# Layer norms of an audio tower: where their statistics are taken, and which engine normalises and copies

## The chip, the cores and the metric

The kernel runs on one core of a Trainium2 chip. A core has five engines, each with its own instruction queue: TensorE (PE, matrix products and transposes), VectorE (DVE), ScalarE (ACT), GpSimd (POOL) and SyncE (SP, which here issues most DMAs). They meet only through semaphores. The metric is the device time of one execution in microseconds; of several runs the median is given.

## What is computed

The reference is a tower of four blocks over 16 sequences of 250 tokens with 256 channels. The parts that matter here:

```python
def _layernorm(x, axis=-1, eps=1e-05):
    m = jnp.mean(x, axis=axis, keepdims=True)
    v = jnp.var(x, axis=axis, keepdims=True)
    return (x - m) / jnp.sqrt(v + eps)

h = _L0_tok_ref(x, ...)                           # token patches
h = h + _L0_attn_ref(_layernorm(h), ...)          # Taylor-expanded linear attention, rms gain
h = h + _L0_ffn_ref(_layernorm(h), ...)           # one of 8 experts
h = h + _L1_attn_ref(_layernorm(h), ...)          # recurrent time mix
h = h + _L1_ffn_ref(_layernorm(h), ...)           # quantised gated MLP
h = h + _L2_attn_ref(_layernorm(h), ...)          # softmax attention, 16 heads
h = h + _L2_ffn_ref(_layernorm(h), ...)           # shared expert and 4 of 16 experts
h = h + _L3_attn_ref(_layernorm(h), ...)          # second norm with gain and shift, long convolution
h = h + _L3_ffn_ref(_layernorm(h), ...)           # two of the experts
```

All values are float32 at the kernel's boundary; every layer begins with a norm of the residual stream h over its 256 channels.

## The kernel before

h stays in SBUF for the whole program as 125 partitions x 32 tiles x 256 channels: a tile is 125 tokens, a sequence is two tiles, a unit (`UT = 4` tiles, 500 tokens) is the grain of the norms, and there are `NU = 8` units. The list `LAYERS` sets the order: token_patches, taylor_attention, top1_experts, recurrent_mix, quantised_mlp, softmax_attention, grouped_experts, long_convolution, top2_experts. A layer is a `with Layer(...)` that takes buffers and semaphores; on leaving it GpSimd clears its semaphores. Inside, each engine has a block with its instructions in a written order, and `nc.Block()` ends when all engines have.

`layer_norm` (L135 to L270) is called seven times, under the names a0ln (before the Taylor attention, with an rms gain), f0ln and f3ln (before the routed experts, with a copy `keep` of the normalised rows for gathering), m1ln (before the recurrent mix; `rows`: it also adds the experts' output, which arrives in eight DMAs, to h), f1ln (quantised MLP), a2ln and f2ln. It produces xT, h normalised with channels on the partitions: two halves of 128 channels x 4000 tokens. Its engines work by units, in loops of two:

- VectorE: four bn_stats (L184), four bn_aggr (L188), variance plus epsilon (L190, with the rms L194), and then normalises the four tiles of the *previous* unit (L206), as `(h - mean) * rstd`, into one of two buffers xn. So unit u+1 is measured while unit u waits for its power.
- GpSimd: variance to the power -0.5 (L237), four columns at a time; with `keep` also the copy of xn (L240).
- TensorE: eight transposes of 125x128 (L252) into one of two PSUM buffers `turned`.
- ScalarE: copies both halves of `turned` to xT (L265 with the gain, L268 without).

`Steps.then` makes an engine wait for its own instruction's result before it goes on. After f1ln one reduction takes the largest absolute value of all of xT (L2432), from which `make_scales` makes the quantiser's scale.

`token_norm` (L2108 to L2183, a3ln) stands ahead of the long convolution and needs no transposes: VectorE measures a unit, GpSimd makes rate and bias (L2174, L2175), ScalarE writes `u` by an Identity with bias and scale (L2182), and VectorE then multiplies by a gain and adds a shift that a DMA loads (L2158, L2159). VectorE waits for that load ahead of the first unit.

The stages that write h for the last time before the next norm do so on VectorE: token patches a unit at a time from PSUM (L457), Taylor attention and softmax attention two tiles per sequence, in the turn of the next sequence (L2083, L1780), the recurrent mix likewise (L3313), the quantised MLP in its last loop (L2669), the grouped experts tile by tile for each of 16 experts (L779, a loop over pairs of experts), and the long convolution four tiles at a time (L2292). The routed experts write rows to DRAM, which m1ln adds.

Of the kernel before, what the change touches and what calls it, by code (L numbers as in the profile page):

```python
# [69 lines left out]
class Core:  # L70


    def __init__(self, nc, ctx, dram, out):
        self.nc, self.ctx, self.dram, self.out, self.rows = nc, ctx, dram, out, None
        self.h = ctx.enter_context(nc.sbuf_tensor("h", [TT, NT, C], F32))
        shapes = {"KR": (TT, KC * C), "KR2": (TT, KC * C), "KI": (TT, KC * C)}
# [42 lines left out]

def constants(core):  # L120

    nc, ident = core.nc, core.ident
    with Layer(core, "const") as L:
        filled = L.sem("filled")
        with nc.Block() as block:

# [8 lines left out]
def layer_norm(core, name, xT, rms_gain=None, keep=None, beside=None, rows=None):  # L135

# [3 lines left out]
    nc, h, ident = core.nc, core.h, core.ident  # L140
    with Layer(core, name) as L:
        stats = L.sb("stats", [TT, 2, UT, 6])
        moments = L.sb("moments", [TT, 2, UT, 2])
        eps_var = L.sb("eps_var", [TT, 2, UT])
        power = L.sb("power", [TT, UT])
        rstd = L.sb("rstd", [TT, 2, UT])
        xn = L.sb("xn", [TT, 2, UT, C])
        turned = [L.ps(f"turned{s}", [P, KC, BANK]) for s in range(2)]
        steps = L.sem("steps")
        power_set = L.sem("power_set")  # L150
        var_ready = L.sem("var_ready")
        rstd_ready = L.sem("rstd_ready")
        xn_ready = L.sem("xn_ready")
        xn_free = L.sem("xn_free")
        out_ready = L.sem("out_ready")
        kept = L.sem("kept")
        rms = rms_gain is not None
        if rows is not None:
            got = L.sb("got", [TT, NT, C])
            arrived = [L.sem(f"arrived{u}") for u in range(NU)]  # L160

        with nc.Block() as block:
# [11 lines left out]
            def _(dve):  # L174
                st = Steps(dve, steps)
                nc.vector.memset(power[:], -0.5).then_inc(power_set, 1)

                def measure(u, s):
                    if rows is not None:
                        mine = h[:, u * UT:(u + 1) * UT, :]  # L180
                        dve.wait_ge(arrived[u], 16)
                        st.then(nc.vector.tensor_tensor(mine, got[:, u * UT:(u + 1) * UT, :], mine, ALU.add))
                    for t in range(UT):
                        ins = nc.vector.bn_stats(stats[:, s, t, :], h[:, ds(u * UT + t, 1), :])  # L184
                    st.then(ins)
                    dve.nop(nofuse=True)
                    for t in range(UT):
                        ins = nc.vector.bn_aggr(moments[:, s, t, :], stats[:, s, t, :])  # L188
# [1919 lines left out]
def token_norm(core, name, u, gain, shift, load, loaded, n_loaded):  # L2108
# [8 lines left out]
    with Layer(core, name) as L:  # L2117
# [14 lines left out]
        with nc.Block() as block:  # L2132
# [6 lines left out]
            def _(dve):  # L2139
# [22 lines left out]
                for i in range(NU + 2):  # L2162
                    if i < NU:
                        measure(i)
# [1316 lines left out]
```

## Time and profile before

| | before |
|---|---|
| runs (us) | 3679.83, 3694.68, 3704.40; median 3694.68 |
| profiled execution | 3689.06, its span 3687.3 |
| mean granted clock of TensorE | 0.900 of full speed |
| TensorE busy | 3021.2 (82%), 20288 instructions |
| VectorE busy | 1800.9 (49%), 3160 |
| ScalarE busy | 1312.0 (36%), 2160 |
| GpSimd busy | 923.6 (25%), 997 |
| costliest line | L779, VectorE, weighted add of the grouped experts: 212.4, idle before it 288.2 |

The span is the stretch from the first to the last recorded instruction of one execution. Busy shares are averages over stages with different limits: an engine can be idle for most of the span and still set the pace of one stage. Idle time is put down to the instruction that ended it.

### The profile page before, as it was taken

How to read it: one execution, taken by the hardware profiler on the slowest of the kernel's cores; microseconds unless marked ns; L12 is line 12 of the kernel's file. 1: busy time of each engine (PE TensorE's matmuls, PEld its weight loads, DVE VectorE, ACT ScalarE, POOL GpSimd, SP SyncE). 2: the span in 40 equal slices, each digit the busy share in tenths (PEclk: the TensorE clock that was granted, in tenths of full speed). 3: DMA queues.
4: the chain of work that ended last, by engine and by line, in shares of the span. 5: the costliest groups of instructions: out<-in, count | busy, mean ns of one | idle time of the engine just before them, and what ended most of it. 6: DMA issues, size and time to landing. Idle time of an engine off the chain costs nothing. (4 is left out here: it accounts for less than half of the span.)

```text
span 3687.3 us, 60454 instructions
## 1 busy us (share of the span) xinstructions
PE 3021.2 (82%) x20288; PEld 2139.6 (58%) x20289; DVE 1800.9 (49%) x3160; ACT 1312.0 (36%) x2160; POOL 923.6 (25%) x997
## 2 busy tenths in 40 slices
PE   7789565588989758788799987899997764899997
PEld 4566254366666533347566654566664332799997
DVE  3243433478888655873455546344445655111111
ACT  2145222245445325751244332333333100343342
POOL 0010144456566310000222211200000540233332
PEclk9889677789999869999799997999998877899999
DMA  1000144100000000000000000000000011766666
GB/s 55 31 1 0 56 144 139 35 2 2 2 2 2 1 26 0 0 0 14 1 0 0 0 0 12 6 9 9 11 9 26 0 53 70 234 179 183 184 176 157
DMA packets 67705, 168.68 MB, mean 46 GB/s; under 512 B 11107, under 2 KB 42454, under 8 KB 57243
## 3 DMA queue, kind: packets, MB, share of 16 engines
q1 hardware_dynamic: 50301, 138.16, 11.2%
q0 software_dynamic: 17280, 28.85, 4.2%
q8 instruction: 80, 1.31, 0.2%
q14 instruction: 44, 0.36, 0.0%
HBM read 137.02 MB, written 34.06 MB: 46 GB/s over the span
## 5 line engine op out<-in xcount | busy, mean ns | idle before, releaser
L779 DVE SCALAR_TENSOR_TENSOR h<-f2ex_y_ps,f_sel,h 125x256 f32 x512 | 212.4, 477 | 288.2 <-PE f2ex_y_ps L737 287.9
L1295 PE MATMUL f3ex_hid_ps<-f3ex_xT,f3ex_w_now 128*128 128x128 f32 x2240 | 266.9, 278 | 17.1 <-DMA f3ex_w<-in_f_w_dram 16.5
L1295 PEld LDWEIGHTS f3ex_hid_ps<-f3ex_xT,f3ex_w_now 128*128 128x128 f32 x2240 | 266.3, 195 | 21.2 <-issue 17.7
L1307 PE MATMUL f3ex_y_ps<-f3ex_w,f3ex_hidT 128*128 x1120 | 253.2, 379 | 0.0
L725 PE MATMUL f2ex_hid_ps<-f_xT,f2ex_w 128*128 x512 | 227.0, 586 | 9.0 <-DMA f2ex_w<-in_f_w_dram 9.0
L737 PE MATMUL f2ex_y_ps<-f2ex_w,f2ex_hid 128*125 128x256 f32 x1024 | 231.5, 379 | 0.0
L737 PEld LDWEIGHTS f2ex_y_ps<-f2ex_w,f2ex_hid 128*125 128x125 f32 x1024 | 191.9, 187 | 55.0 <-ACT f2ex_hid L762 29.2
L1307 PEld LDWEIGHTS f3ex_y_ps<-f3ex_w,f3ex_hidT 128*128 128x128 f32 x1120 | 207.4, 190 | 25.3
L1379 ACT ACTIVATE f3ex_hidT<-f3ex_hid_ps,f_b 128x128 f32<-128x128 f32 x560 | 156.3, 375 | 172.5 <-PE f3ex_hid_ps L1295 172.1
L3265 DVE COPY_PREDICATED m_a<-m_inside,m_a_ps 128x1024 f32<-128x1024 int32 x128 | 193.8, 1578 | 37.2 <-PE m_a_ps L3044 37.2
L1273 POOL DMA_INDIRECT f_y_rows<-f3ex_y,f_target x70 | 111.0, 1586 | 331.7 <-DVE f3ex_y L1354 328.8
L1752 DVE TENSOR_REDUCE a_top<-a_s_ps 125x4 f32<-125x1000 f32 x128 | 147.7, 1196 | 61.7 <-PE a_s_ps L1534 61.7
L1379 ACT ACT_TABLE_LOAD x55 | 70.6, 1283 | 301.0 <-PE f3ex_hid_ps L1295 215.1
L760 ACT ACTIVATE f2ex_relu<-f2ex_hid_ps 128x500 f32<-128x500 f32 x128 | 75.2, 587 | 284.9 <-PE f2ex_hid_ps L725 284.9
L725 PEld LDWEIGHTS f2ex_hid_ps<-f_xT,f2ex_w 128*128 128x128 f32 x512 | 98.0, 192 | 101.9 <-issue 98.5
L1336 DVE COPY f3ex_xT<-f3ex_xT_ps 128x256 f32<-128x256 f32 x70 | 29.7, 425 | 226.9 <-PE f3ex_xT_ps L1285 226.9
L3044 PE MATMUL m_a_ps<-m_rm,m_ks 32*128 32x128 f32 x3072 | 120.9, 290 | 17.8 <-DVE m_a L3265 9.6
L1351 DVE TENSOR_TENSOR f3ex_y_raw<-f3ex_y_ps,f_b 128x256 f32<-128x256 f32 x70 | 29.7, 424 | 216.4 <-PE f3ex_y_ps L1307 216.4
L3044 PEld LDWEIGHTS m_a_ps<-m_rm,m_ks 32*128 32x128 f32 x3072 | 102.2, 191 | 49.5 <-issue 24.9
L2174 POOL TENSOR_TENSOR a3ln_rstd<-a3ln_both_var,a3ln_power 125x4 f32<-125x4 f32 x8 | 13.5, 1688 | 467.2 <-DVE a3ln_both_var L2152 467.2
L2829 POOL TENSOR_TENSOR m_ks<-m_ks,m_spans 128x256 f32<-128x256 f32 x96 | 64.5, 672 | 198.5 <-PE m_a_ps L3044 197.2
L2831 POOL TENSOR_TENSOR m_rm<-m_rm,m_spans 128x512 f32<-128x512 f32 x96 | 110.0, 1146 | 0.0
(580 smaller groups left out, 6386.6 us busy)
## 6 DMA issues: line engine op xcount, KB each, us to landing
f3ex_w_now<-in_f_w_dram SPq DMA_DIRECT2D x70, 1024.0 KB, 5.3
f0ex_w_now<-in_f_w_dram SPq DMA_DIRECT2D x40, 256.0 KB, 3.1
f3ex_w<-in_f_w_dram SPq DMA_DIRECT2D x1, 8192.0 KB, 28.3
f2ex_w<-in_f_w_dram SPq DMA_DIRECT2D x32, 128.0 KB, 2.1
f_x_rows<-f0p_keep SPq DMA_DIRECT2D x1, 4000.0 KB
m1ln_got<-f_y_rows SPq DMA_DIRECT2D x8, 500.0 KB
f_y_rows<-h SPq DMA_DIRECT2D x1, 4000.0 KB
f_x_rows<-f3p_keep SPq DMA_DIRECT2D x1, 4000.0 KB
```

Of the source, the lines that this page charges most:

```text
L725: ins = nc.tensor.matmul(hid_ps[q % 2][:, 0:UNIT], w1_sb[s][:, k, m * P:(m + 1) * P], xT[:, k, ds((i * 2 + u) * UNIT, UNIT)], start=(k == ...
L737: ins = nc.tensor.matmul(y, hid[:, q % 2, t * TT:(t + 1) * TT], w2_sb[s][:, m, :], start=(m == 0 and t % 2 == 0), stop=(m == tiles - 1), s ...
L760: nc.scalar.activation(relu[:, q % 2, :], hid_ps[q % 2][:, 0:UNIT], ACT.Relu).then_inc(relued, 1)
L779: ins = nc.vector.scalar_tensor_tensor(out=mine, in0=y, scalar=weight, in1=mine, op0=ALU.mult, op1=ALU.add)
L1273: pool.indirect_dma_start(y_rows, at, y[:, i % DEEP, :], None, compute_op=ALU.add).then_inc(stored[i % DEEP], 16)
L1295: ins = nc.tensor.matmul(hid_ps[at % 2][m // PER][:, m % PER, :], w1_now[:, at % W1_DEEP, k * F + m * P:k * F + (m + 1) * P], xT[:, at % 2 ...
L1307: ins = nc.tensor.matmul(y_ps[s][:], hidT[:, s, m, :], w2_sb[:, ds(e, 1), m * C:(m + 1) * C].rearrange("p a f -> p (a f)"), start=(m == 0) ...
L1379: ins = nc.scalar.activation(hidT[:, s, m, :], hid_ps[s][c][:, j, :], ACT.Gelu, bias=b1_sb[:, ds(e, 1), m:m + 1].rearrange("p a b -> p (a ...
L1752: V.tensor_reduce(top[:, g % 2, :, 2 * j:2 * j + 2, HD * (1 - g % 2)].rearrange("p a m -> p m a"), s_ps[0:HALF, 2 * j:2 * j + 2, :, 0:SEQ] ...
L2831: G.tensor_tensor(later, later, over[:, :, 0:1].unsqueeze(1).broadcast_to([P, 2, count, span]), ALU.mult).then_inc(level_ready, 1)
L3044: ins = nc.tensor.matmul(a_ps[:, m, at:at + HALF], ks[rows, s, c, mine], right, start=True, stop=True, skip_group_check=True)
L3265: V.copy_predicated(out, keep, got).then_inc(a_dve, 1)
```

## The change

Two tensors live for the whole program: `core.stats`, the bn_stats of each of the 32 tiles, and `core.power`, filled with -0.5 once. A helper `tile_stats` issues bn_stats for given tiles. Each stage that writes h for the last time calls it right behind that write (after waiting for the write's own semaphore): token patches and quantised MLP per unit, long convolution per four tiles, grouped experts for the last expert only (whose turn is taken out of the loop), softmax and Taylor attention two tiles per sequence, the recurrent mix two tiles of the sequence before the last one collected, behind the fourth take of a turn, and for the last two sequences at the end.

In the norms without `rows` VectorE only aggregates: unit 0 first, then units 1 to 7 in one go, with minus the mean beside it; GpSimd raises 125x4 and then 125x28 columns to the power and multiplies the bias. Of each unit VectorE normalises two tiles and ScalarE the other two; of each transposed unit VectorE copies the first half of the channels to xT and ScalarE the second. Loops are written out. `keep` is copied by GpSimd after the powers. m1ln keeps its statistics, by units; there ScalarE normalises all four tiles and makes both copies. f1ln's largest values are taken per unit (`peak`) and the single reduction is gone. In `token_norm` statistics are gone, aggregation is in the same two groups and stands ahead of the wait for the load, and gain and shift follow. A norm has ten semaphores where it had eight.

```diff
+def tile_stats(core, tiles):
+    nc = core.nc
+    for t in tiles:
+        if isinstance(t, int):
+            nc.vector.bn_stats(core.stats[:, t, :], core.h[:, t, :])
+        else:
+            nc.vector.bn_stats(core.stats[:, ds(t, 1), :].rearrange("p a n -> p (a n)"), core.h[:, ds(t, 1), :].rearrange("p a c -> p (a c)"))
...
+                nc.vector.memset(core.power[:], -0.5)
...
+    FIRST = 0 if rows is not None else 2
+    GROUPS = [(u, u + 1) for u in range(NU)] if rows is not None else [(0, 1), (1, NU)]
+    group_of = [next(g for g, (a, b) in enumerate(GROUPS) if a <= u < b) for u in range(NU)]
...
+                def measure(g):
                     if rows is not None:
...
+                        mine = h[:, tiles(g), :]
+                        dve.wait_ge(arrived[g], 16)
+                        st.then(V.tensor_tensor(mine, got[:, tiles(g), :], mine, ALU.add))
+                        for t in range(tiles(g).start, tiles(g).stop):
+                            ins = V.bn_stats(core.stats[:, t, :], h[:, t, :])
+                        st.then(ins)
+                        dve.nop(nofuse=True)
+                    for t in range(tiles(g).start, tiles(g).stop):
+                        ins = V.bn_aggr(moments[:, t, :], core.stats[:, t, :])
                     st.then(ins)
...
+                    V.tensor_scalar(bias[:, tiles(g)], moments[:, tiles(g), 0], -1.0, None, ALU.mult)
+                    ins = V.tensor_scalar(eps_var[:, tiles(g)], moments[:, tiles(g), 1], LN_EPS, None, ALU.add)
                     if rms:
                         st.then(ins)
...
+                        ins = V.scalar_tensor_tensor(out=eps_var[:, tiles(g)], in0=eps_var[:, tiles(g)], scalar=1e-24 / C,
+                                                     in1=moments[:, tiles(g), 1], op0=ALU.mult, op1=ALU.max)
                     ins.then_inc(var_ready, 1)
...
+                def normalise(u):
+                    dve.wait_ge(rate_ready, group_of[u] + 1)
+                    if u >= 2:
                         dve.nop(nofuse=True)
...
+                        dve.wait_ge(made, u - 1)
+                        if keep is not None:
+                            dve.nop(nofuse=True)
+                            dve.wait_ge(kept, u - 1)
+                    for t in range(FIRST):
+                        at = u * UT + t
+                        ins = V.tensor_scalar(xn[:, u % 2, t, :], h[:, at, :], moments[:, at, 0:1], rstd[:, at:at + 1],
+                                              ALU.subtract, ALU.mult)
+                    ins.then_inc(dve_normed, 1)
...
+                def take(u):
+                    dve.wait_ge(made, u + 1)
+                    if rms:
+                        ins = V.tensor_scalar(xT[:, 0, unit(u)], turned[u % 2][:, 0, 0:UNIT], rms_gain[:, 0:1], None, ALU.mult)
+                    else:
+                        ins = V.tensor_copy(xT[:, 0, unit(u)], turned[u % 2][:, 0, 0:UNIT])
+                    ins.then_inc(dve_out, 1)
+                    if peak is not None:
+                        dve.wait_ge(dve_out, u + 1)
+                        dve.nop(nofuse=True)
+                        dve.wait_ge(act_out, u + 1)
+                        V.tensor_reduce(peak[:, u:u + 1], xT[:, :, unit(u)], AX.XY, ALU.max, apply_absolute_value=True)
...
+                    measure(0)
+                    measure(1)
+                    for u in range(NU):
+                        normalise(u)
+                        if u >= 1:
+                            take(u - 1)
+                    take(NU - 1)
...
+                for g in range(len(GROUPS)):
+                    pool.wait_ge(var_ready, g + 1)
+                    st.then(G.tensor_tensor(rstd[:, tiles(g)], eps_var[:, tiles(g)], core.power[:, tiles(g)], ALU.pow))
+                    G.tensor_tensor(bias[:, tiles(g)], bias[:, tiles(g)], rstd[:, tiles(g)], ALU.mult).then_inc(rate_ready, 1)
                 if keep is not None:
...
+                    for u in range(NU):
+                        pool.wait_ge(dve_normed, u + 1)
+                        pool.nop(nofuse=True)
+                        pool.wait_ge(act_normed, u + 1)
+                        G.tensor_copy(keep[:, u * UT:(u + 1) * UT, :], xn[:, u % 2, :, :]).then_inc(kept, 1)
...
+                for u in range(NU):
+                    if FIRST:
+                        pe.wait_ge(dve_normed, u + 1)
+                        pe.nop(nofuse=True)
+                    pe.wait_ge(act_normed, u + 1)
+                    if u >= 2:
+                        pe.nop(nofuse=True)
+                        pe.wait_ge(act_out, u - 1)
+                        if FIRST:
+                            pe.nop(nofuse=True)
+                            pe.wait_ge(dve_out, u - 1)
...
+                    for t in range(FIRST, UT):
+                        at = u * UT + t
+                        ins = A.activation(xn[:, u % 2, t, :], h[:, at, :], ACT.Identity, bias=bias[:, at:at + 1], scale=rstd[:, at:at + 1])
+                    ins.then_inc(act_normed, 1)
...
+                    for k in range(1 if FIRST else 0, KC):
...
                 def tokens(u):
                     dve.wait_ge(y_ready, u + 1)
                     V.tensor_copy(h[:, u * UT:(u + 1) * UT, :], y_ps[u % 2][:].rearrange("p a (b c) -> p (a b) c", c=C)).then_inc(y_free, 1)
+                    dve.wait_ge(y_free, u + 1)
+                    dve.nop(nofuse=True)
+                    tile_stats(core, range(u * UT, (u + 1) * UT))
...
+                            if last:
+                                dve.wait_ge(y_free, e * NU + i * 2 + u + 3)
+                                dve.nop(nofuse=True)
+                                tile_stats(core, [(i * 2 + u) * UT + t for t in range(UT)])
+                with dve.Fori(0, n_experts // slots - 1) as pair:
+                    for s in range(slots):
+                        expert(pair * slots + s, s, pair)
+                for s in range(slots):
+                    expert(n_experts - slots + s, s, n_experts // slots - 1, last=(s == slots - 1))
...
                     V.tensor_tensor(mine, side_ps[0:HALF, :, :], mine, ALU.add).then_inc(y_added, 1)
+                    dve.wait_ge(y_added, b + 1)
+                    dve.nop(nofuse=True)
+                    tile_stats(core, [b * 2 - 2, b * 2 - 1])
...
+        GROUPS = [slice(0, UT), slice(UT, NT)]
...
+                for g in GROUPS:
+                    measure(g)
                 dve.wait_ge(loaded, n_loaded)
-                for i in range(NU + 2):
-                    if i < NU:
-                        measure(i)
-                    if i >= 2:
-                        gained(i - 2)
+                for i in range(NU):
+                    gained(i)
...
+            layer_norm(core, "f1ln", xT, beside=load, peak=x_max)
             with nc.Block() as block:
                 @block.vector
                 def _(dve):
                     nc.vector.memset(rounder[:], ROUND)
                     nc.vector.memset(unrounder[:], -ROUND)
-                    nc.vector.reduce_max(x_max[:].rearrange("p (k u) -> p k u", k=KC),
-                                         xT[:].rearrange("p k (u n) -> p k u n", u=NU), AX.X, apply_absolute_value=True)
...
+                def measure(b):
+                    dve.wait_ge(added, b)
+                    dve.nop(nofuse=True)
+                    tile_stats(core, [b * 2 - 2, b * 2 - 1])
                 def turn(b, s, last=False):
                     for n in range(N):
                         if n < MASKED:
                             take_pairs(b, s, n)
                         if n == 0 and b > 0:
                             collect(b)
+                        if n == 3 and b > 1:
+                            measure(b - 1)
...
+                measure(SEQS - 1)
                 inverse(SEQS)
                 scale(SEQS, 1)
                 add(SEQS)
+                measure(SEQS)
```

The lines taken out of `layer_norm` are those of the kernel above. The two hunks in Taylor attention and long convolution are like the one in softmax attention, with two and four tiles.

## Rows read from the trace of the kernel before

**Rows 1.** The page: busy us, share of the span and instructions of each engine.
```profile
PE 3021.2 (82%) x20288; PEld 2139.6 (58%) x20289; DVE 1800.9 (49%) x3160; ACT 1312.0 (36%) x2160; POOL 923.6 (25%) x997
```
**Rows 2.** Instructions of L265, L268: duration ns min/median/max, first and last start us, forms.
```profile
L265 ACT ACTIVATE a_xT<-a0ln_turned,a_gamma x16: 669/674/678, 184.2 to 207.7; 128x500 f32 x16
...
L268 ACT ACTIVATE f0p_xT<-f0ln_turned x16: 581/584/587, 394.4 to 421.3; 128x500 f32 x16
...
L268 ACT ACTIVATE f1x_xT<-f1ln_turned x16: 581/584/589, 1304.3 to 1326.5; 128x500 f32 x16
L268 ACT ACTIVATE a_xT<-a2ln_turned x16: 581/584/590, 1748.6 to 1771.1; 128x500 f32 x16
L268 ACT ACTIVATE f_xT<-f2ln_turned x16: 581/585/588, 2225.4 to 2247.6; 128x500 f32 x16
L268 ACT ACTIVATE f3p_xT<-f3ln_turned x16: 581/585/588, 3013.5 to 3040.5; 128x500 f32 x16
```
**Rows 3.** Timeline of f1ln: start, us, engine, line, operation, [idle before <-releaser].
```profile
1296.28 0.43 DVE L184 BATCH_NORM_STATS2 f1ln_stats<-h 125x6 f32<-125x256 f32 x1 [3.55 <-PEq L96]
...
1302.25 1.93 PE L252 MATMUL f1ln_turned<-ident,f1ln_xn 125*128 125x125 f32 x8 [10.25 <-DVE f1ln_xn L206]
...
1303.61 0.38 DVE L188 BATCH_NORM_AGGREGATE f1ln_moments<-f1ln_stats 125x2 f32<-125x6 f32 x4
...
1304.11 1.38 DVE L206 TENSOR_SCALAR f1ln_xn<-h,f1ln_moments,f1ln_rstd 125x256 f32 x4
...
1305.41 1.40 DVE L184 BATCH_NORM_STATS2 f1ln_stats<-h 125x6 f32 x4
...
1328.50 8.48 DVE L2432 TENSOR_REDUCE f_x_max<-f1x_xT 128x16 f32<-128x8000 f32 x1
```
**Rows 4.** Stretches: length, busy of PE, PEld, DVE, ACT, POOL, PEclk, DMA share, GB/s.
```profile
1298.50:1327.10 28.60, 15.17 (x64) 12.45 (x64) 23.84 (x95) 8.53 (x16) 9.32 (x8) 0.50 0.17 72
...
210.00:225.00 15.00, 12.33 (x100) 9.59 (x104) 2.79 (x7) 5.50 (x10) 2.94 (x5) 0.83 0.01 1
```
**Rows 5.** GpSimd's instructions of L237, L2174 and L2175, columns as rows 2.
```profile
L237 POOL TENSOR_TENSOR f0ln_rstd<-f0ln_eps_var,f0ln_power x8: 1006/1007/1008, 388.7 to 416.2; 125x4 f32<-125x4 f32 x8
...
L2174 POOL TENSOR_TENSOR a3ln_rstd<-a3ln_both_var,a3ln_power x8: 1007/1912/1913, 2845.6 to 2872.0; 125x4 f32<-125x4 f32 x8
...
L2175 POOL TENSOR_TENSOR a3ln_bias<-a3ln_less,a3ln_rstd x8: 200/372/375, 2846.7 to 2874.0; 125x4 f32<-125x4 f32 x8
```
**Rows 6.** Timeline of f0ln: a copy of a unit to `keep`.
```profile
392.50 1.04 POOL L240 COPY f0p_keep<-f0ln_xn 125x1024 f32 x1 [2.82 <-DVE f0ln_xn L206]
```
**Rows 7.** Timeline of m1ln: the add of a unit's arrived rows.
```profile
657.98 1.23 DVE L182 TENSOR_TENSOR h<-m1ln_got,h 125x1024 f32<-125x1024 f32 x1 [0.44 <-DMA m1ln_got<-f_y_rows]
```
**Rows 8.** Timeline of a3ln.
```profile
2843.30 1.40 DVE L2145 BATCH_NORM_STATS2 a3ln_stats<-h 125x6 f32<-125x256 f32 x4 [6.71 <-DMA a_skip<-in_a_skip_dram]
...
2852.08 2.08 ACT L2182 ACTIVATE a_u<-h,a3ln_bias,a3ln_rstd 125x256 f32<-125x256 f32 x4 [1.07 <-POOL a3ln_bias L2175]
...
2877.84 1.22 DVE L2159 TENSOR_TENSOR a_u<-a_u,a_shift 125x1024 f32<-125x1024 f32 x1
```
**Rows 9.** Timelines of the stages that write h: what waits where.
```profile
156.56 3.37 PE L400 MATMUL tok_prep_ps<-tok_K,tok_F 125*125 125x256 f32 x8 [2.66 <-DVEq L517]
...
287.96 0.16 DVE L2064 COPY a_v_sum<-a_o_ps 128x2 f32<-128x2 f32 x1 [1.24 <-PE a_o_ps L1941]
...
1015.59 0.86 DVE L3240 SCALAR_TENSOR_TENSOR m_mixed<-m_side,m_mf,m_xx 128x250 f32<-128x250 f32 x2 [1.42 <-PE m_side L2869]
...
2003.27 1.20 DVE L1752 TENSOR_REDUCE a_top<-a_s_ps 125x4 f32<-125x1000 f32 x1 [0.16 <-PE a_s_ps L1534]
...
2005.06 0.48 PE L1551 MATMUL a_s_ps<-a_q,a_k 32*125 32x250 f32 x2
...
2825.25 3.32 DVE L779 SCALAR_TENSOR_TENSOR h<-f2ex_y_ps,f_sel,h 125x256 f32 x8 [3.48 <-PE f2ex_y_ps L737]
...
2930.49 1.27 POOL L2316 TENSOR_TENSOR a_Y<-a_prod 125x512 f32<-125x512 f32 x1 [5.47 <-PE a_y_ps L2253]
```

More of the change, by code:

```diff
@@ L233, in _ @@
-                with pool.Fori(0, NU // 2) as i:
-                    for s in range(2):
-                        u = i * 2 + s
-                        pool.wait_ge(var_ready, u + 1)
-                        nc.gpsimd.tensor_tensor(rstd[:, s, :], eps_var[:, s, :], power[:], ALU.pow).then_inc(rstd_ready, 1)
-                        if keep is not None:
-                            pool.wait_ge(xn_ready, u + 1)
-                            nc.gpsimd.tensor_copy(keep[:, ds(u * UT, UT), :], xn[:, s, :, :]).then_inc(kept, 1)
+                st = Steps(pool, pool_steps)
@@ new lines, in take @@
+                def take(u):
+                    act.wait_ge(made, u + 1)
+                    for k in range(1 if FIRST else 0, KC):
+                        if rms:
+                            ins = A.activation(xT[:, k, unit(u)], turned[u % 2][:, k, 0:UNIT], ACT.Copy, scale=rms_gain[:, k:k + 1])
+                        else:
+                            ins = A.activation(xT[:, k, unit(u)], turned[u % 2][:, k, 0:UNIT], ACT.Copy)
+                    ins.then_inc(act_out, 1)
+                for u in range(NU):
+                    normalise(u)
+                    if u >= 1:
+                        take(u - 1)
@@ L767, in _, with expert @@
                 dve.sem_inc(y_free, 2)
-                def expert(e, s, turn):
+                def expert(e, s, turn, last=False):
                     with dve.Fori(0, NU // 2) as i:
@@ L2170, in _ @@
                 st = Steps(pool, pool_steps)
-                pool.wait_ge(power_set, 1)
-                for i in range(NU):
-                    pool.wait_ge(var_ready, i + 1)
-                    st.then(nc.gpsimd.tensor_tensor(rstd[:, unit(i)], both_var[:, unit(i)], power[:], ALU.pow))
-                    nc.gpsimd.tensor_tensor(bias[:, unit(i)], less[:, unit(i)], rstd[:, unit(i)], ALU.mult).then_inc(rate_ready, 1)
+                for n, g in enumerate(GROUPS):
+                    pool.wait_ge(var_ready, n + 1)
+                    st.then(nc.gpsimd.tensor_tensor(rstd[:, g], both_var[:, g], core.power[:, g], ALU.pow))
+                    nc.gpsimd.tensor_tensor(bias[:, g], less[:, g], rstd[:, g], ALU.mult).then_inc(rate_ready, 1)
             @block.scalar
```

149 lines of the change are left out of this document (53 added, 96 removed).

## The prediction

> **What bounds the kernel now.** I read the page first: TensorE is busy 82% of the span, VectorE 49%, ScalarE 36%, GpSimd 25% [rows 1]. That is an average over nine stages with different limits, so I looked for the stages that the change shortens, the norms, and asked what sets their pace. The rows of one line's instructions by tile [rows 2] give each norm's first and last copy to xT: 23.5 us apart in a0ln, 26.9 in f0ln, 22.2 in f1ln, 22.5 in a2ln, 22.2 in f2ln, 27.0 in f3ln. Nothing of the next stage can read a finished xT before that last copy, so a norm's length is on the path. The timeline of f1ln [rows 3] shows what fills it. From the first bn_stats (1296.28) to the first copy (1304.3 [rows 2]) it is a lead of 8.0; to the last copy's end (1326.5 + 0.58) it is 30.8. A unit costs VectorE 1.40 of statistics, 0.38 of aggregation and 1.38 of normalising, 3.2 with the small ones, and that is the pitch: the transposes wait for xn (10.25 idle before the first ones). The table by stretch [rows 4] confirms it: of 28.60 us VectorE is busy 23.84, TensorE 15.17, ScalarE 8.53. f1ln adds a gap of 1.4 and a reduction of 8.48 over all of xT. In f0ln and f3ln the pitch is longer because GpSimd's pow (1.01) and copy to `keep` (1.04) are in turn with VectorE [rows 5, 6].
>
> With the same lead and 0.6 for the last copy, the lengths are a0ln 32.2, f0ln 35.5, f1ln 30.8, a2ln 31.1, f2ln 30.8, f3ln 35.6. In m1ln the rows of y arrive by DMA and set the pace: its add waits for the arrival, not for an engine [rows 7]. a3ln makes no xT; VectorE idles 6.71 until a load lands at 2843.30 and its last instruction ends at 2877.84 + 1.22 = 2879.06, 42.5 after the idle began at 2836.6 [rows 8].
>
> **The change inside a norm.** Removed are 32 bn_stats (1.40 per unit) and half of the normalising on VectorE, and half of the copies on ScalarE; ScalarE gains two Identity passes per unit (four take 2.08 [rows 8], so two 1.05), VectorE one copy from PSUM. I count from the first VectorE instruction:
> - Unit 0: four aggregations (0.38), two small instructions, pow 1.01, the new mult 0.20 [rows 3, 5] and hand-overs: its rate is there at about 2.1.
> - Units 1 to 7 are one group: 28 aggregations at 0.38/4 each are 2.65, so the variances are there at 3.5. Then GpSimd raises 125x28 to a power in one instruction, call it P, and multiplies: rate at 3.95 + P.
> - Unit 1 normalised by both engines: 1.3 later. Then the loop. The two xn buffers let a normalise of unit u begin when the transposes of u-2 have ended, and ScalarE first copies unit u-2: hop 0.12, copy 0.55, two Identity 1.10, hop 0.13, transposes 1.93 are 3.83 for two units, a pitch of 1.92. Busy times per unit are below it: TensorE 1.7, ScalarE 1.65, VectorE 1.4. Seven units 13.4, last copy 0.7.
>
> The norm ends at 19.4 + P. **P is the largest unknown.** No row has a pow wider than four columns. Bounds from the rows: 125x4 pow 1.01 against 0.20 for a mult of the same shape [rows 5]. If the extra 0.81 is paid once an instruction, P is 1.1; if it is arithmetic paid per column, P is 0.20 + 7 x 0.81 = 5.9. I take the second: the plain mult shows that issuing a GpSimd instruction is at most 0.20, and no row shows a set-up that only pow would have. The 125x4 pow of a3ln has a median of 1.91 beside VectorE's two-operand passes [rows 5], which says that the price can also stretch; that is not in the sum, as VectorE does few such passes in the new norms.
>
> [...]
>
> Gains with P = 5.9 (end at 25.3): a0ln 32.2 - 25.3 = 6.9, f0ln 10.2, a2ln 5.8, f2ln 5.5, f3ln 10.3. f1ln has a reduction per unit instead of the one of 8.48, so 1.06 more on VectorE, which makes it the bound at about 2.65 a unit: 25.3 + 7 x 0.73 + 1.1 = 31.5 against 30.8 + 8.5, gain 7.8. a3ln: `gained` costs 2.45 a unit (two passes of 1.22 [rows 8]) and becomes the bound; it starts at 2844.8 after the load, has all rates at 2846.5 and waits once for ScalarE's next 2.08; end about 2867, gain 11.8. m1ln: the pace stays that of the DMA, but after the last arrival ScalarE normalises four tiles (2.08 instead of VectorE's 1.38) and a mult is added: loss 1.2. Sum 57.1. With P = 1.1 each of the six plain norms and a3ln end earlier: 88.8.
>
> The new keep copies on GpSimd (1.04 each [rows 6]) run after both pows, against a pitch of 1.92; they are hidden unless P grows past the point where they pile up behind it, which costs at most one copy, 1.0. ScalarE's Identity needs no further table: a3ln's start 1.07 behind the rate's hand-over [rows 8].
>
> **The statistics moved into the stages.** Each place adds four bn_stats (1.40 [rows 3]) or two (0.70) and a wait for VectorE's own write, which I put at 0.1 to 0.15. What hides them:
> - Token patches: the next unit's prepared product waits for VectorE's queue (2.66 idle, released by it [rows 9]) once, +1.5; the last unit's statistics follow the last write, +1.5.
> - Taylor: VectorE idles 1.24 for TensorE in a turn [rows 9] against 0.85 added; tail 0.85 and 0.5 for the last turn, in which that cover is half gone. Without it, 15 x 0.85 = 13.
> - Recurrent: VectorE idles 1.42 waiting for TensorE in a turn [rows 9], against 0.85 added; tail 0.85. If that cover is elsewhere in the turn than the statistics, 15 turns x 0.85 = 13.
> - Quantised MLP: tail only, 1.5.
> - Softmax: behind the h write VectorE's queue holds the row maxima; the first ends at 2003.27 + 1.20 = 2004.47 and the product at 2005.06 needs its buffer [rows 9]: slack 0.53 against 0.75 to 1.0 of delay, so 0.2 to 0.4 in 15 turns, about 4, and 0.85 at the tail.
> - Grouped experts, last expert only: VectorE is busy 3.32 for two units and idle 3.48 before them [rows 9], 1.74 a unit against 1.5; tail 1.5.
> - Long convolution: the reader of the product waits 5.47 for TensorE [rows 9], so a shift of 1.5 on VectorE is hidden; tail 1.5.
>
> Sum 14.5. No DMA is added or moved. Behind f0ln and f3ln the stores and the router's loads are issued by SP as before; they may start some 10 earlier.
>
> **Sum.** 57.1 - 14.5 = 43 at P = 5.9; 74 at P = 1.1. Two smaller terms of opposite sign: a unit now changes engine more often (two normalisers, two copiers, 0.1 to 0.2 each unit: 7 x 6 x 0.2 = 8 at most), and the clock. In the norms the granted clock is 0.50, the lower level (1.2 GHz), with TensorE busy 53%; it was 0.83 over 210 to 225, where TensorE was busy 82% [rows 4]. With transposes in 1.7 of every 1.92 it may be granted 2.4 GHz within a norm; then the transposes halve and ScalarE's 1.65 becomes the pitch: 7 x 6 x 0.27 = 11 more gained. The Trainium skill, TensorE: Matmul & The Clock Gate, section What's actually happening, calls the throttled state the default and says that activity releases it; by that the clock case is the likely one, and the sum would be 11 better. I let the two cancel but lean a little to the clock: 47 less.
>
> The profiled execution took 3689.06, its span is 3687.3, the median of the three runs is 3694.68; all terms come from that one execution, 0.15% under the median, so I take them off the median: 3694.7 - 47 = **3648 us**.
>
> **Rivals.**
> - *The wide pow is nearly free or the clock rises in all norms.* P at 1.1 would give 74, 3620; P = 5.9 with the clock 54, 3641. For it: TensorE's density. Against: the per-column reading of the pow. Taken as "under 3632": 0.2.
> - *The gain is mostly eaten.* The chain normalise, transpose, copy, normalise has four hand-overs per two units; at a pitch of 2.4 rather than 1.92 six norms lose 7 x 6 x 0.5 = 20, and recurrent mix exposes 13: 43 - 33 = 10, 3685. For it: a hop of 0.12 (transposes' end at 1302.25 + 1.93, copy at 1304.3 [rows 2, 3]) is that of one wait, and now two to four stand before the transposes. Against: the busy times per unit leave 0.2 to 0.5 of room. Within 1%: 0.28.
> - *Slower, one mechanism:* the statistics are exposed where they moved to. All of them cost 32 x 7 x 0.35 = 78, with some 110 waits at 0.1 another 11: 89. In the norms they were on the path too, but there the gain is 57 as worked out; if VectorE's queue is in fact the pace of recurrent, softmax, grouped and taylor, the time is 3694.7 - 57 + 89 = 3727. It decides from 57 exposed on, four times what I count. Against: the idle rows [rows 9]. 0.05.
>
> **How the numbers follow.** My forecast (3632 to 3658) has 0.47, the better case 0.20, the eaten gain 0.28, slower 0.05. About 1%, 37 us, is what a measurement of this kernel can tell from no change; faster by more than that needs 3657.7 or less: 0.67, within 0.28, slower 0.05. The range goes from P at its lower bound with some of the clock's gain (3610) to most of the gain eaten (3682).
>
> **What would show it.** The rows of the wide pow: near 6 us or near 1. The distance from first to last copy in f1x, f_xT and a_xT: 13 to 16 against 22.2 to 22.5. The granted clock over those stretches: 0.50 or above. The reduction at f1: eight of about 1.06, none of 8.48. Softmax turns 0.2 to 0.4 longer; recurrent turns unchanged; grouped's last expert as the others. It is wrong if the pitch of the norms stays above 2.5, if the statistics show as idle of TensorE in recurrent mix, or if ScalarE shows table loads in the norms.

## The result

The changed kernel takes 3651.04 us (median of four runs, 3645.76 to 3653.84) against 3693.86 for the kernel before; the ratio is 0.9885, with a 95% interval of 0.985 to 0.992. The forecast was 3648. The profiled execution has a span of 3652.1 (3687.3 before), so 35.2 us are to be accounted for by the two traces; the medians differ by 42.8. The forecast sum, 43 (47 with the lean to the clock), agrees, but its terms do not, and that is the subject here. All times below are in microseconds unless marked ns.

The page of the changed kernel answers to [rows 1]: VectorE lost 114 instructions, ScalarE gained 80, and TensorE's work is the same.

```profile
PE 3019.9 (83%) x20288; PEld 2134.3 (58%) x20289; DVE 1786.6 (49%) x3046; ACT 1348.6 (37%) x2240; POOL 901.2 (25%) x969
```

The next rows are the changed kernel's instructions by line (duration ns min/median/max, first and last start us, forms): the two powers (L259), the copies to xT (L310), the transposes (L283) and the largest values (L239).

```profile
L259 POOL TENSOR_TENSOR f2ln_rstd<-f2ln_eps_var,power x2: 1025/2961/4897, 2202.4 to 2204.5; 125x4 f32<-125x4 f32 x1, 125x28 f32<-125x28 f32 x1
...
L310 ACT ACTIVATE f1x_xT<-f1ln_turned x8: 564/587/587, 1302.9 to 1320.3; 128x500 f32<-128x500 f32 x8
...
L310 ACT ACTIVATE f_xT<-f2ln_turned x8: 562/570/588, 2210.8 to 2221.7; 128x500 f32<-128x500 f32 x8
...
L283 PE MATMUL f1ln_turned<-ident,f1ln_xn x64: 415/415/467, 1297.4 to 1319.9; 125*128 125x125 f32 x64
...
L283 PE MATMUL f2ln_turned<-ident,f2ln_xn x64: 270/271/467, 2205.2 to 2221.4; 125*128 125x125 f32 x64
...
L239 DVE TENSOR_REDUCE f_x_max<-f1x_xT x8: 1194/1194/1196, 1303.5 to 1321.1; 128x1 f32<-128x1000 f32 x8
```

In f2ln the first and last copies are 10.9 apart, 22.2 before [rows 2]: a pitch (the time from one unit to the next) of 1.56, under the 1.92 of the sum. The transposes say why: their median is 271 ns in f2ln and 415 in f1ln. The timeline of f2ln shows the stretch ahead of that (start, us, engine, line, operation, [idle before <-releaser]).

```profile
2201.65 0.38 DVE L204 BATCH_NORM_AGGREGATE f2ln_moments<-stats 125x2 f32<-125x6 f32 x4 [2.54 <-PEq L98]
...
2202.21 1.95 DVE L204 BATCH_NORM_AGGREGATE f2ln_moments<-stats 125x2 f32<-125x6 f32 x28
...
2204.53 4.90 POOL L259 TENSOR_TENSOR f2ln_rstd<-f2ln_eps_var,power 125x28 f32<-125x28 f32 x1 [0.84 <-DVE f2ln_eps_var L207]
...
2209.78 1.09 ACT L301 ACTIVATE f2ln_xn<-h,f2ln_bias,f2ln_rstd 125x256 f32<-125x256 f32 x2 [4.97 <-POOL f2ln_bias L260]
2209.78 0.73 DVE L224 TENSOR_SCALAR f2ln_xn<-h,f2ln_moments,f2ln_rstd 125x256 f32<-125x256 f32 x2 [4.69 <-POOL f2ln_bias L260]
```

The wide power takes 4.90, and ScalarE and VectorE stand idle for it, 4.97 and 4.69. Over stretches of f2ln behind the power, of f2ln up to it and of f1ln (length, busy of PE, PEld, DVE, ACT, POOL, PEclk, DMA share, GB/s) the granted clock differs:

```profile
2209.70:2222.40 12.70, 8.66 (x56) 7.33 (x56) 9.94 (x22) 11.04 (x22) 0.05 (x1) 0.83 0.00 1
2201.70:2209.70 8.00, 1.90 (x8) 1.54 (x8) 3.33 (x38) 1.09 (x2) 6.32 (x4) 0.50 0.00 1
1301.80:1322.30 20.50, 13.32 (x56) 10.77 (x56) 18.93 (x30) 11.54 (x22) 0.09 (x1) 0.50 0.00 0
```

For an account by stages I cut both traces at the first VectorE instruction of each norm and at the end of its last copy (f1ln: its last reduction; a3ln: its last shift). Microseconds gained, minus is lost:

| | forecast | traces | | forecast | traces |
|---|---|---|---|---|---|
| a0ln | 6.9 | 10.7 | token patches | -3.0 | -14.6 |
| f0ln | 10.2 | 13.4 | Taylor attention | -1.35 | -4.6 |
| m1ln and the stretch ahead of it | -1.2 | -1.2 | first experts | 0 | in m1ln's row |
| f1ln | 7.8 | 12.2 | recurrent mix | -0.85 | -1.2 |
| a2ln | 5.8 | 8.6 | quantised MLP | -1.5 | -1.5 |
| f2ln | 5.5 | 9.9 | softmax attention | -4.85 | -5.8 |
| a3ln | 11.8 | 14.8 | grouped experts | -1.5 | -3.7 |
| f3ln | 10.3 | 13.2 | long convolution | -1.5 | -1.0 |
| | | | last experts | 0 | -13.9 |
| sum (before rounding) | 57.1 | 81.6 | sum (before rounding) | -14.5 | -46.4 |

The cut does not part m1ln from the first experts in the same way in both kernels: before, m1ln's first VectorE instruction is a memset that stands 6.9 ahead of the first add of arrived rows, and the changed kernel has none. So the two are taken together; cut at that add, m1ln gained 0.2 and the first experts lost 1.3.

The norms gave some 25 more than forecast, the stages took 32 more. Two stages make up 25.5 of the second: token patches with 11.6 more than forecast, and the last experts with 13.9, where nothing was to be lost.

The last experts can be read from the two traces. Kernel before, behind f3ln (SP's issues and the first product of the router):

```profile
3042.41 0.33 SPq L569 DMA_DIRECT2D f3rt_wg<-in_f_wg_dram  x1
...
3047.30 5.57 PE L593 MATMUL f3rt_logit_ps<-f3p_xT,f3rt_wg 128*8 128x500 f32 x8 [7.46 <-DMA f3rt_wg<-in_f_wg_dram]
```

Changed kernel:

```profile
2971.30 0.34 SPq L1101 DMA_DIRECT2D f_y_rows<-h  x1
2993.23 12.87 SPq L620 DMA_DIRECT2D f3rt_wg<-in_f_wg_dram  x1
...
3011.58 5.80 PE L644 MATMUL f3rt_logit_ps<-f3p_xT,f3rt_wg 128*8 128x500 f32 x8 [20.30 <-DMA f3rt_wg<-in_f_wg_dram]
```

At the norm's start SP issues the store of h, 4 MB. While SP stands in the issue of the router's weights, the DMA engines move 121 GB/s (length, busy of PE, PEld, DVE, ACT, POOL, PEclk, DMA share, GB/s):

```profile
2993.20:3006.10 12.90, 0.00 (x0) 0.00 (x0) 0.00 (x0) 0.00 (x0) 0.45 (x2) 0.60 0.34 121
```

At that rate 4.1 MB take about 34 us (an estimate from this row and the size of h). The norm used to last about as long, 35.5. Now it takes 22.3, SP stands 12.87 in the issue of the router's weights, and TensorE's idle time ahead of the router goes from 7.46 to 20.30: the whole gain of f3ln is given back.

### The profile page after: what moved, and what is told of

The parts are those of the page before. It is cut to its first block and busy times, and to the rows that moved or that the text cites. A ratio compares the mean times of both kernels' runs of the same rounds, so it can differ in the third digit from the quotient of the medians.

```text
span 3652.1 us, 59885 instructions
## 1 busy us (share of the span) xinstructions
PE 3019.9 (83%) x20288; PEld 2134.3 (58%) x20289; DVE 1786.6 (49%) x3046; ACT 1348.6 (37%) x2240; POOL 901.2 (25%) x969
## 5 line engine op out<-in xcount | busy, mean ns | idle before, releaser
L1355 PE MATMUL f3ex_hid_ps<-f3ex_xT,f3ex_w_now 128*128 128x128 f32 x2240 | 266.8, 278 | 17.6 <-DMA f3ex_w<-in_f_w_dram 16.9
L1355 PEld LDWEIGHTS f3ex_hid_ps<-f3ex_xT,f3ex_w_now 128*128 128x128 f32 x2240 | 266.3, 195 | 21.7 <-issue 18.2
L3107 PE MATMUL m_a_ps<-m_rm,m_ks 32*128 32x128 f32 x3072 | 121.6, 291 | 17.7 <-DVE m_a L3328 9.8
L3107 PEld LDWEIGHTS m_a_ps<-m_rm,m_ks 32*128 32x128 f32 x3072 | 102.6, 192 | 49.8 <-issue 25.4
```

The source lines that it names most:

```text
L1355: ins = nc.tensor.matmul(hid_ps[at % 2][m // PER][:, m % PER, :], w1_now[:, at % W1_DEEP, k * F + m * P:k * F + (m + 1) * P], xT[:, at % 2 ...
L3107: ins = nc.tensor.matmul(a_ps[:, m, at:at + HALF], ks[rows, s, c, mine], right, start=True, stop=True, skip_group_check=True)
```

## The experiments

Theory at the outset: the statistics' move is the main gain; the wide power, the router's weights behind the store, and a disturbed clock in token patches are what it cost. Rivals stand with each run.

**1. late_store: the store of h behind the router's loads.**

```diff
-                    sp.dma_start(y_rows[0:TOK, :].rearrange("(t p) c -> p t c", p=TT), h[:]).then_inc(rows_stored, 16)
...
-            store = StoreRows([(x_rows.rearrange("(t p) c -> p t c", p=TT), keep[:])], rows_stored)
+            late = [(y_rows[0:TOK, :].rearrange("(t p) c -> p t c", p=TT), h[:])] if adding else []
+            store = StoreRows([(x_rows.rearrange("(t p) c -> p t c", p=TT), keep[:])] + late, rows_stored)
```

> The store of h to the rows of y (4 MB) is issued behind the router's loads instead of beside the norm of the last experts; nothing else differs from the changed kernel. Theory 1 (the router's weights queue behind that store on the transfer queue): the idle time before the first router product falls from 20.3 us to about 5 to 7, the last stage from 660 to about 647 us, the whole to about 3638 us. Rival (the wait for the router's weights is not from the queue, or the stores are merely waited for later, by the first gather): the last stage stays at 658 to 662, the whole at 3651.

Measured: 3631.02, ratio to before 0.984 (0.9814 to 0.9866). The same rows of its trace:

```profile
2995.77 0.33 SPq L620 DMA_DIRECT2D f3rt_wg<-in_f_wg_dram  x1
...
2996.53 29.80 SPq L1042 DMA_DIRECT2D f_y_rows<-h  x1
...
2997.40 5.22 PE L644 MATMUL f3rt_logit_ps<-f3p_xT,f3rt_wg 128*8 128x500 f32 x8 [3.59 <-DMA f3rt_wg<-in_f_wg_dram]
```

The idle time falls to 3.59, the last stage to 642.6 (660.2 in the changed kernel, 646.3 before). SP now stands 29.80 in the issue of the store of h, behind the store of the normalised rows, and nobody waits for that: GpSimd stands idle 42.92 ahead of the first gather, 42.82 in the changed kernel. Theory 1 holds. The last stage gained 17.6 where 13 was expected, since the weights now land sooner than before the change (3.59 idle for 7.46). The medians differ by 20, the two profiled spans by 15.0.

**2. pow_groups: the wide power cut in two.**

```diff
-    GROUPS = [(u, u + 1) for u in range(NU)] if rows is not None else [(0, 1), (1, NU)]
+    GROUPS = [(u, u + 1) for u in range(NU)] if rows is not None else [(0, 1), (1, 3), (3, NU)]
```

The long convolution's norm is cut alike.

> The wide power over units 1 to 7 (28 columns, 4.90 us) is cut in two: units 1 and 2 (8 columns), then 3 to 7 (20 columns), in all norms but the one with arriving rows. Theory 1 (both normalising engines stand idle for the wide power): with 1.01 us for 4 and 4.90 for 28 columns the 8 columns take about 1.7, unit 1 has its rate 4 us earlier, each of six norms is 3 to 4 us shorter, but that of the last experts gives it back in its router; about 18 less, 3633 us. Rival (a power is paid mostly per instruction, or the units behind it wait as long): 8 columns take over 3 us and the whole stays within 5 us of 3651.

Measured: 3625.32, ratio 0.9829 (0.9802 to 0.9855).

```profile
L259 POOL TENSOR_TENSOR f2ln_rstd<-f2ln_eps_var,power x3: 1025/1787/3532, 2181.0 to 2184.3; 125x4 f32<-125x4 f32 x1, 125x8 f32<-125x8 f32 x1, 125x20 f32<-125x20 f32 x1
```

The power costs 1.03, 1.79 and 3.53 for 4, 8 and 20 columns, 4.90 for 28: 0.16 a column and 0.3 to 0.5 an instruction. Norms by trace: a0ln 18.4 (21.8 in the changed kernel), f1ln 25.4 (28.5), a2ln 23.9 (27.3), f2ln 17.0 (20.7): 3.1 to 3.7 each, as expected. f0ln stays at 21.7 (22.0), f3ln at 21.2 (22.3), where 3 to 4 less was expected too: there the copies to `keep` stand behind all powers on GpSimd, and xn is only free again behind them. The trace of this run has that wait in f0ln:

```profile
398.99 1.09 ACT L301 ACTIVATE f0ln_xn<-h,f0ln_bias,f0ln_rstd 125x256 f32<-125x256 f32 x2 [2.47 <-POOL f0p_keep L266]
```

The whole gained 26 on the medians, 8 more than expected; by trace the norms give 16.4 of it, the rest lies in stages that were not touched (softmax 445.8 for 451.7, recurrent mix 625.3 for 630.3), which vary from run to run.

**3. stats_in_norm: the statistics back in the norms, sharing kept.** All calls of `tile_stats` and their waits are gone.

```diff
+                    for t in range(tiles(g).start, tiles(g).stop):
+                        ins = V.bn_stats(core.stats[:, t, :], h[:, t, :])
+                    st.then(ins)
+                    dve.nop(nofuse=True)
                     for t in range(tiles(g).start, tiles(g).stop):
                         ins = V.bn_aggr(moments[:, t, :], core.stats[:, t, :])
...
-                    dve.wait_ge(y_free, u + 1)
-                    dve.nop(nofuse=True)
-                    tile_stats(core, range(u * UT, (u + 1) * UT))
```

> The statistics are taken in the norms again (unit 0, then units 1 to 7), the sharing of normalising and copies stays. Theory 1 (moving them gains in the norms what 32 of them cost there and costs the stages 32.6 us, token patches among them with 14.6 because the statistics disturb TensorE's clock there): norms 11 us longer each, the long convolution's 7, the last experts' norm eats its own; stages back to their lengths of before, token patches at 176: about 3681 us. Rival (the longer token patches have nothing to do with the statistics, the clock's ups and downs differ from run to run): token patches stay at 185 to 191, the whole about 3694.

Measured: 3685.23, ratio 0.9984 (0.9968 to 1.0), between the sums of the two theories (3681 and 3694). With the statistics in the norms, the rest of the change gains next to nothing; moving them is worth 34 on top. This is not the price of sharing by itself, because here the statistics of units 1 to 7 are batched as well, and both normalising engines wait for them and for the wide power:

```profile
2228.61 9.24 DVE L200 BATCH_NORM_STATS2 stats<-h 125x6 f32<-125x256 f32 x28
```

Sharing with the statistics in the norms unit by unit was not run. The norms are 9.1 to 9.7 longer than in the changed kernel (11 expected), but a2ln only 3.4. Token patches took 189.6 without any statistics in them: the theory that the statistics there make them long falls.

**4. unshared: statistics in the stages, one engine normalises, one copies, power by units.**

```diff
-    FIRST = 0 if rows is not None else 2
+    FIRST = 0 if rows is not None else UT
-    GROUPS = [(u, u + 1) for u in range(NU)] if rows is not None else [(0, 1), (1, NU)]
+    GROUPS = [(u, u + 1) for u in range(NU)]
...
                         normalise(u)
+                        if u + 2 < NU:
+                            measure(u + 2)
```

> The statistics stay in the stages, but VectorE normalises all tiles and ScalarE makes all copies, and power and aggregation go unit by unit (4 columns), as before the change; the norm with arriving rows and the long convolution's norm are those of the changed kernel. Theory 1 (moving the statistics is nearly the whole gain): VectorE's pitch is 0.38 + 0.17 + 1.38 and waits, about 2.1, the lead 3.5, so norms of 22 to 24 us, the quantised MLP's 32; about 3660 us. Rival (sharing is worth as much as moving): norms of 27 and more, 3680 us and above.

Measured: 3632.84, ratio 0.9835 (0.9811 to 0.986): 18 *less* than the changed kernel, where 9 more was expected. Theory 1 is right in the direction, but its 3660 is 27 too high: in f2ln VectorE takes 1.79 from one unit to the next, where 2.1 was put. f1ln's largest values per unit and the long convolution's norm stay here as in the changed kernel, so this is the move together with those two. Norms by trace are 20.2 (a0ln), 27.4 (f1ln), 24.8 (a2ln), 17.7 (f2ln), 1 to 3 shorter than with sharing; f0ln 22.9 and f3ln 22.5 are slightly longer. The six norms that differ give 7 of the 20 by which the profiled spans differ; the rest lies in stages that this edit leaves alone.

```profile
L313 ACT ACTIVATE f_xT<-f2ln_turned x16: 581/586/589, 2191.6 to 2203.6; 128x500 f32<-128x500 f32 x16
```

First to last copy is 12.0 here, 10.9 with sharing: the shared pitch is the shorter one, but ScalarE's first copy starts 9.2 behind the norm's first instruction there, 5.1 here. As the change was made, the wide power took more than sharing gave. pow_groups, which shares and has a narrower second power, has each of these six norms 0.7 to 2.0 shorter than this run.

**5. before_1, before_2, before_3, after_1: the two kernels again, for token patches.**

> The kernel before, unaltered, profiled again. Five profiles of changed kernels have token patches at 188.6 to 190.5 us and the Taylor attention at 180.8 to 183.5, whether the statistics are there or in the norms; the one profile of before has 175.9 and 178.1. Theory 1 (the clock's phase falls differently from run to run and the first profile of before was a lucky one): token patches at 180 to 190 here, the Taylor attention at 179 to 183. Rival (something common to the changed kernels lengthens them): 175 to 177 and 178 again.

> The kernel before, unaltered, once more, with the same two theories: token patches at 180 to 190 us if the phase decides, at 175 to 177 if something common to the changed kernels does.

> The kernel before, unaltered, profiled again, with the same two theories: 0.91 and 176 to 178 us, or 0.81 and 185.

> The changed kernel, unaltered, profiled again: the granted clock of 80 to 135 us. It was 0.81 in all six profiles of changed kernels and in one of three of before, 0.91 in the other two. Theory 1 (the pattern is a matter of the run): 0.91 and token patches below 185 us can come here. Rival (the changed kernels always have the low one): 0.81 and 188 to 195.

Measured lengths of token patches: before 175.9 (the first profile), 185.5, 177.6, 188.4; changed kernel 190.5 (the first profile), 185.5. The whole took 3695.57, 3685.13 and 3698.43 in the three runs of before, and 3640.01 in after_1. That last time is 5.8 under the fastest of the four in the result, so of the 18 to 26 by which runs 1, 2 and 4 lie under the changed kernel's median, several can belong to the run; their intervals also touch that of the result (0.985 to 0.992) at its edge. The stretch from 80 to 135 us, first in the first profile of before:

```profile
80.00:135.00 55.00, 51.31 (x182) 31.40 (x181) 11.45 (x32) 16.22 (x24) 0.00 (x0) 0.91 0.07 29
```

in before_1:

```profile
80.00:135.00 55.00, 51.31 (x160) 30.80 (x158) 11.38 (x31) 16.22 (x24) 0.00 (x0) 0.81 0.07 29
```

in the first profile of the changed kernel:

```profile
80.00:135.00 55.00, 51.31 (x158) 30.93 (x158) 15.59 (x43) 15.81 (x24) 0.00 (x0) 0.81 0.04 15
```

and in after_1:

```profile
80.00:135.00 55.00, 51.31 (x180) 31.22 (x179) 15.58 (x43) 16.21 (x24) 0.00 (x0) 0.91 0.07 29
```

TensorE is busy 51.3 in all four and gets 158 to 160 products done in two, 180 to 182 in the other two. The granted clock takes either pattern in either kernel; before_3 has 0.81 and 188.4, before_2 0.91 and 177.6. So the 14.6 of the first comparison holds some 10 that belong to the run (185.5 against 175.9 with the same kernel). But after_1 came out only half as theory 1 had it: its clock is 0.91, its length not below 185 but 185.5, 8 to 10 over the two executions of before with 0.91. This one stretch does not carry the whole difference.

The whole stage nearly does. Between TensorE's first and last product of the stage the lower level (0.50) was granted for 42.1, 61.5, 49.5 and 67.3 in the four executions of before, 64.4 and 56.3 in the two of the changed kernel, 67.6 in stats_in_norm and 74.8 in combined, the longest with 194.6. (Ahead of the first record of the clock the level is read from the length of the products.) Take half of that time as lost, which is an estimate, and take it off the time from the first product to the end of the stage: 132.1 to 132.4 are left for the four of before, 134.1 to 135.1 for the seven with statistics there, and 133.7 for stats_in_norm. So of the 14.6 some 3 are left beside the clock, where 3.0 was forecast for the statistics, and stats_in_norm has about half of that without them. Whether the changed kernels get less of the higher level by chance or for a reason, these executions do not decide.

**6. combined, and unshared_late.** combined has late_store, the powers in four groups, and two `keep` copies ahead of the last power; unshared_late is run 4 with late_store.

```diff
+    GROUPS = [(u, u + 1) for u in range(NU)] if rows is not None else [(0, 1), (1, 2), (2, 4), (4, NU)]
...
                 for g in range(len(GROUPS)):
+                    if keep is not None and g == len(GROUPS) - 1:
+                        keep_unit(0)
+                        keep_unit(1)
                     pool.wait_ge(var_ready, g + 1)
```

> The changed kernel with the store of h behind the router's loads, with the powers in four groups (units 0; 1; 2 and 3; 4 to 7), and, in the routed experts' norms, with the first two copies of the normalised rows ahead of the last power. Theory 1 (the two faults are independent): norms of 16 to 18 us (a0ln, f0ln, f2ln, f3ln), f1ln 24, a2ln 22 to 23, the last stage 643 to 647; 3651 less 30 less 14 to 17, about 3605 us. Rival (what one gives the other takes, since the last stage waits for the stores anyway, or smaller groups add as much on GpSimd as they save): 3620 us or more.

> Statistics in the stages, no sharing, powers unit by unit (as the run unshared), and the store of h behind the router's loads. Set against the run combined, which differs by the sharing and by its four groups of powers, it prices the sharing. Theory 1 (sharing is worth the 1 to 2.5 us a norm that the profiles show, once the power is not wide): about 3633 less 16, 3616 us, some 12 above combined. Rival (sharing is worth nothing): 3600 to 3608 us.

Measured: combined 3604.13, ratio 0.9762 (0.9738 to 0.9787), as expected in the sum; that is twice the gain of the change. Of the norms, f2ln (17.5) is within what was expected, a0ln (18.6), f0ln and f3ln (20.3 each, for 16 to 18), f1ln (25.7 for 24) and a2ln (23.1 for 22 to 23) are longer; the last stage is 642.0 for 643 to 647. unshared_late 3618.35, ratio 0.9799 (0.9773 to 0.9826): the sharing, with the finer powers and the two copies, comes out as worth about 14, in line with theory 1. By trace the six norms that differ are 10.1 shorter in sum in combined. The size is not firm: the two intervals overlap, and two of the six executions of unshared_late took 3604.

## Why the prediction came out, step by step

- **Bound before.** The reading of [rows 2 to 4] fits what came: with the 32 bn_stats taken off VectorE and nothing shared, run 4, a norm's unit costs VectorE 1.79 (one normalising to the next in f2ln) where it cost 3.2, and f2ln takes 17.7 for 30.6. Run 3, with the statistics back on VectorE, leaves 0.9984.
- **P.** P was taken at 5.9, with bounds 1.1 and 5.9; measured is 4.90, near the column end, as chosen. By 1.0 each in six norms this is 6 of the 25 that the norms gave more. The four widths of run 2 show where it was off: of a power, 0.3 to 0.5 is paid once an instruction, and the sum took 0.20 for that and put the rest on the columns.
- **Lengths before.** f1ln took 40.7 before: the working names a gap of 1.4 ahead of the last reduction and then leaves it out (30.8 + 8.5), which is 1.4 of the 4.4 that f1ln gained more. a2ln was given the lead of f1ln, 8.0, and had 12.8, so it took 35.9 and not 31.1: its first power starts 8.0 behind the norm's first instruction. In the changed kernel it starts 7.8 behind, and a2ln takes 27.3 where f2ln takes 20.7. The profile shows nothing that GpSimd waits for there, and the cause was not tried:

```profile
1730.46 1.05 POOL L259 TENSOR_TENSOR a2ln_rstd<-a2ln_eps_var,power 125x4 f32<-125x4 f32 x1 [102.62 <-issue]
```

- **The pitch and the clock.** The pitch was put at 1.92, with 11 more for the clock as an extra and 8 against it for hand-overs. In f2ln it is 1.56 with a granted clock of 0.83 and transposes at 271 ns; ScalarE, 11.04 of 12.70 busy, sets the pace, as the clock case said. The hand-overs' term did not show there. Its 28 aggregations took 1.95, where the sum had 2.65. First and last copies are 10.9 apart in f2ln and 11.4 in a2ln, under the 13 to 16 named as a sign, and 17.4 in f1ln, over it: f1ln stayed at 0.50, and there VectorE with its reductions (1.19 each instead of 1.06) is busy 18.93 of 20.50 and sets a pitch of 2.49, where 2.65 was forecast. No table load of ScalarE stands in the norms. The Trainium skill, TensorE: Matmul & The Clock Gate, section What's actually happening, says that the clock is throttled by default and released by activity; f2ln agrees with it: 0.50 while TensorE was busy 1.90 of 8.00, 0.83 when it was busy 8.66 of 12.70. In f1ln the clock stayed at 0.50 with TensorE busy 13.32 of 20.50, so the forecast had no row from which to say which norm would get the higher level.
- **a3ln, m1ln.** a3ln gained 14.8 for 11.8. In m1ln the stretch from the last add of arrived rows to the end took 10.10 for 9.20, a loss of 0.9 where 1.2 was worked out.
- **The step that failed:** "Behind f0ln and f3ln the stores and the router's loads are issued by SP as before; they may start some 10 earlier." They did start earlier, and just that was the loss: the store of h had not drained. It cost 13.9 against the kernel before, and run 1 won back 17.6. The question that the working put to each wait, what is late next once this norm is shorter, was not put to SP's queue. The rival of the eaten gain had other mechanisms in mind.
- **Moved statistics.** Softmax lost 5.8 for 4.85 by the mechanism named: products that did not wait for VectorE now do, behind the two bn_stats of the turn. Behind three rows of the changed kernel stands how long and how often the weight loads of these products waited for the row maxima (us, times), in before, in stats_in_norm and in the changed kernel.

```profile
2008.82 0.75 DVE L128 BATCH_NORM_STATS2 stats<-h  x2 [0.21 <-DVE h L1840]
2009.53 2.31 DVE L1812 TENSOR_REDUCE a_top<-a_s_ps 125x4 f32<-125x1000 f32 x2
...
2010.78 0.48 PE L1611 MATMUL a_s_ps<-a_q,a_k 32*125 32x250 f32 x2 [0.15 <-DVE a_top L1812]
...
  PEld a_s_ps L1551: 19.8, 18
...
  PEld a_s_ps L1603: 20.1, 19
...
  PEld a_s_ps L1611: 27.6, 31
```

  These waits are 19.8 to 20.1 in all four profiles of before and in stats_in_norm, and 27.0 to 27.9 in all seven with the statistics in the stage, so the mechanism is shown. The length of the stage is not a measure of it: 439.2 to 445.9 in the four profiles of before, 442.1 in combined. MLP (-1.5) and long convolution (-1.0) are as worked out. Recurrent mix (-1.2) too, but it varies between 624.8 and 633.7 over all runs. Grouped experts lost 3.7 for 1.5; 2.2 of that stands in stats_in_norm too.

  Token patches and Taylor attention are mis-sized: the first as told in 5; the second is 182.8 in the changed kernel and 183.5 in stats_in_norm, against 177.9 to 179.3 before, so it is not the statistics. The traces show that it is the clock at the end of the stage. From 165.0 behind its start on, which is 53 to 55 products in each, the rows are, for before, the changed kernel and combined:

```profile
373.38:386.49 13.11, 6.60 (x53) 3.59 (x52) 3.26 (x10) 2.62 (x6) 0.31 (x1) 0.84 0.00 0
377.31:395.06 17.75, 10.44 (x55) 5.40 (x54) 4.76 (x12) 2.89 (x6) 0.31 (x1) 0.61 0.00 0
378.15:392.24 14.09, 6.35 (x54) 3.66 (x54) 4.66 (x12) 2.78 (x6) 0.31 (x1) 0.97 0.00 0
```

  The 4.6 are all in this stretch, where the granted clock is 0.61 instead of 0.84. combined, with the statistics there and 0.97, has 179.1, 1.0 over the first profile of before, where 1.35 was forecast. Why the clock falls earlier was not tried.
- **The sum** was right by luck: 25 missed in the norms and 32 missed in the stages have opposite signs, and by the account above some 15 of the 32, in token patches and Taylor attention, go with the granted clock in those two stages. The forecast named a gain eaten on the way as a rival, and 32 us more than counted were eaten; that the norms would give more than the sum by nearly as much stood in the rival of the clock, at 11.

## What to carry over

When a stage is made shorter, look at every transfer issued at its start: one that used to drain behind it is now in front of the next stage's loads in the same queue. Batching small instructions of a slow engine is a loss when most of their price is per column and their consumers work unit by unit; give the first units their own small ones. And a change that bundles a move with a redistribution of work should be split and timed in halves: here the move without the sharing gained no less than the whole, and the sharing paid only when its batching was undone.

## What was not expected of the hardware

GpSimd's power costs about 0.16 us a column and 0.3 to 0.5 an instruction (1.03, 1.79, 3.53, 4.90 for 4, 8, 20, 28). An SP issue can stand still while an earlier 4 MB store of its queue is moving (12.87 and 29.80 us here). And TensorE's granted clock can differ over the same 55 us of the same program, 0.91 or 0.81, and a stage's length from run to run by 10 us; one profile of each kernel is not enough to charge such a difference to a change.
